# A graph layer's weight stream: undivided and paired tiles in turn, and four pieces of work moved

**Profiler page.** How to read it: one execution, slowest core, us unless ns; L and a number is a source line. 1 busy time by engine, 2 the same in 40 slices (tenths; PEclk the granted TensorE clock), 3 DMA queues, 4 the chain that set the end, 5 groups by cost and what they waited for, 6 DMA issues and landing times.

```text
span 146.0 us, 3832 instructions
## 1 busy us (share of the span) xinstructions
PE 133.4 (91%) x1558; PEld 118.5 (81%) x1558; DVE 105.0 (72%) x205; ACT 53.9 (37%) x158; POOL 76.8 (53%) x76
## 2 busy tenths in 40 slices
PE   5969969999999999999999999999999599999920
PEld 5868959988899999999999997778799598877810
DVE  0457557689999999859255999998899425755462
ACT  3202120177766311111111369996773320153210
POOL 6998898997001910000037065789999997100010
PEclk9999995599999999999999999999999999999995
DMA  5999999999999999999999999999300000000003
GB/s 108 279 313 317 342 347 347 349 349 347 351 351 347 346 329 320 345 345 349 346 348 349 346 346 345 348 350 326 104 4 2 0 4 0 4 0 0 0 0 108
DMA packets 36178, 34.71 MB, mean 238 GB/s; under 512 B 2984, under 2 KB 35952, under 8 KB 36160
## 3 DMA queue, kind: packets, MB, share of 16 engines
q1 hardware_dynamic: 17920, 17.37, 38.8%
q10 hardware_dynamic: 17696, 16.98, 37.8%
q0 software_dynamic: 544, 0.12, 0.5%
HBM read 34.06 MB, written 0.39 MB: 236 GB/s over the span
## 4 chain that ended last, share of the span: by engine, by line
PE 63%; issue 12%; DMA 10%; DVE 10%; ACTq 2%; ACT 1%; POOLq 0%; POOL 0%; DVEq 0%
PE acc L900 42%; PE wide L914 8%; DMA raw<-in_L_gnn_wq 7%; DVE wt L622 4%; PE misc L1004 4%; DVE scratch L711 3%; DMA x_nodes<-in_x 3%; PE wide L953 1%; PE acc L1049 1%; ACTq L306 1%; PE misc L925 1%; PE misc L968 1%; PE acc L980 1%; PE misc L1016 1%; DVE small L687 1%
## 5 line engine op out<-in xcount | busy, mean ns | idle before, releaser
L622 DVE STREAM_TRANSPOSE wt<-raw 128x1024 f32<-128x1024 f32 x56 | 65.9, 1217 | 16.1 <-DMA raw<-in_L_gnn_wq 7.0
L432 POOL TENSOR_TENSOR wa_prod<-gat_w_sb,gat_a_all 128x1024 f32<-128x1024 f32 x14 | 32.2, 2327 | 32.5 <-DMA gat_w_sb<-in_L_gnn_W 23.6
L900 PE MATMUL acc<-xT,wt 128*64 128x96 f32 (+1 forms) x576 | 45.1, 271 | 2.7 <-ACT qT L482 1.4
L900 PEld LDWEIGHTS acc<-xT,wt 128*64 128x64 f32 (+1 forms) x576 | 41.6, 164 | 6.7 <-issue 3.3
L500 ACT ACTIVATE wa_prod<-wa_prod 128x1024 f32<-128x1024 f32 x14 | 14.7, 1053 | 9.3 <-POOL wa_prod L432 7.2
L914 PE MATMUL wide<-wt,vT 128*96 128x256 f32 x64 | 14.5, 380 | 0.0
L900 PE MATMUL acc<-kT,wt 128*64 128x96 f32 (+1 forms) x192 | 13.9, 259 | 0.0
L900 PE MATMUL acc<-qT,wt 128*64 128x96 f32 (+1 forms) x192 | 13.8, 259 | 0.0
L900 PEld LDWEIGHTS acc<-kT,wt 128*64 128x64 f32 (+1 forms) x192 | 12.9, 155 | 0.9
L900 PEld LDWEIGHTS acc<-qT,wt 128*64 128x64 f32 (+1 forms) x192 | 12.9, 155 | 0.8
L1004 PE MATMUL misc<-qT,wt 128*64 128x96 f32 x256 | 11.4, 248 | 1.5 <-DVE qT L728 1.5
(11 more groups left out here) (170 smaller groups left out, 162.0 us busy)
## 6 DMA issues: line engine op xcount, KB each, us to landing
raw<-in_L_gnn_wk SPq DMA_DIRECT2D x8, 256.0 KB, 12.6
raw<-in_L_gnn_wk ACTq DMA_DIRECT2D x8, 256.0 KB, 12.9
raw<-in_L_gnn_wiq SPq DMA_DIRECT2D x8, 256.0 KB, 11.2
raw<-in_L_gnn_wiq ACTq DMA_DIRECT2D x8, 256.0 KB, 11.4
raw<-in_L_gnn_wik SPq DMA_DIRECT2D x8, 256.0 KB, 10.7
raw<-in_L_gnn_wik ACTq DMA_DIRECT2D x8, 256.0 KB, 8.9
gat_w_sb<-in_L_gnn_W SPq DMA_DIRECT2D x8, 256.0 KB, 11.5
gat_w_sb<-in_L_gnn_W ACTq DMA_DIRECT2D x8, 256.0 KB, 11.8
```

Of the source, the lines that this page charges most:

```text
L432: nc.gpsimd.tensor_tensor(wa_prod[:, turn % 2, :], w_cols[:, k, :], gat_a_all[:, side, :], ALU.mult).then_inc(wa_prod_ready, 1)
L622: nc.vector.transpose(o, i).then_inc(wt_ready, 1)
L900: last = nc.tensor.matmul(acc[turn % 2][c:c + PE_COLS[j], j * N:(j + 1) * N], wt[:, slot, at:at + PE_COLS[j]], rhs[:, k, :], start=(k == 0 ...
```

**Timings so far.**

- median of 3 runs: 147.14 us (146.89 to 147.48)
- the profiled execution: 147.74 us, span 146.0 us
- TensorE matmul, weight load busy: 133.4 us (91%), 118.5 us (81%)
- VectorE, ScalarE, GpSimd busy: 105.0, 53.9, 76.8 us
- HBM: 34.06 MB read; 335 to 349 GB/s between 21 and 103 us
- granted TensorE clock: 1.00 of full speed in most stretches, 0.76 between 21 and 35 us

**Reference program.**

```python
q, k, v = x @ wq.T + bq, x @ wk.T + bk, x @ wv.T + bv
q2, k2, v2 = heads(q @ wiq.T + biq), heads(k @ wik.T + bik), heads(v @ wiv.T + biv)   # 16 heads of 64
attn = softmax(einsum('hnd,hmd->hnm', q2, k2) / 8 + mask)          # mask: from the edges and their types
x = layernorm(x + (attn @ v2) @ wo.T + bo)
h = x @ W                                                          # graph attention
al, ar = h @ a[:d], h @ a[d:]
e = exp(-leaky_relu(al[src] + ar[dst], 0.1))
h = segment_sum(e * h[dst], src) / (segment_sum(e, src) + 1e-5)
x = layernorm(x + elu(h))
```

**Patch.** Column products: instead of dividing the first half of every tile into two matmuls of 64 columns and leaving the second half whole (128 columns), even tiles are divided in both halves and odd tiles in none. The projection keeps 64. ScalarE issues its loads of tiles 5 to 10 one place later. The scores stand behind tile 16 instead of 17, and their masks behind the transposes of tiles 17 to 20. ScalarE's `add_up` begins a tile earlier and stays one turn ahead. VectorE evacuates the second oT ahead of its two products.

```diff
     PE_COLS = (64, 128)
+    PROJECT_COLS = 64
...
-    LOADS_AT = {0: (6,), 1: (7,), 2: (8,), 3: (9, 10), 4: (11,), 5: (12,), 6: (13,), 7: (14,), 9: (15,), 10: (16,),
+    LOADS_AT = {0: (5,), 1: (6,), 2: (7,), 3: (8, 9), 4: (10, 11), 5: (12,), 6: (13,), 7: (14,), 9: (15,), 10: (16,),
                 12: (17,), 13: (18,), 14: (19,), 15: (20,), 16: (21, 22), 17: (23,), 18: (24,)}
...
-            for tile in range(3, NRAW):
+            for tile in range(3, NRAW - 1):
                 load(act, tile, ODD_BANDS)
...
-                if tile == 17:
-                    add_up((0,))
+                if tile in (16, 17):
+                    add_up((tile - 16,))
                 if tile == 18:
                     exps(0)
-                    add_up((1,))
+                    add_up((2,))
             exps(2)
             load(act, T_WO + 1, ODD_BANDS)
-            add_up((2,))
+            add_up((3,))
             exps(1)
-            add_up((3,))
+            add_up((4,))
             exps(3)
             load(act, T_WO + 2, ODD_BANDS)
-            add_up((4,))
+            add_up((5,))
             evacuate_probsT((0, 2))
             evacuate_v2(0)
             load(act, T_WO + 3, ODD_BANDS)
-            add_up((5, 6, 7))
+            add_up((6, 7, 8))
             evacuate_probsT((1, 3))
-            add_up((8,))
+            add_up((9,))
             evacuate_v2(1)
-            add_up(range(9, POOL_TURNS))
+            add_up(range(10, POOL_TURNS))
...
-                if tile == 18:
+                if tile == 17:
                     dve.wait_ge(mask_ready, 1)
-                if 18 <= tile < 22:
-                    mask_scores(BANK_ORDER[tile - 18])
+                if 17 <= tile < 21:
+                    mask_scores(BANK_ORDER[tile - 17])
...
             divide_mix(1)
+            evacuate_oT(1)
             products_with_a((6, 7))
-            evacuate_oT(1)
             residual_1(0)
...
-                m, slot = matrix_of(tile), tile % NWT
+                m, slot, cols = matrix_of(tile), tile % NWT, PE_COLS[tile % 2]
...
-                        for c in range(0, P, PE_COLS[j]):
+                        for c in range(0, P, cols):
                             at = k * TR + j * P + c
-                            last = nc.tensor.matmul(acc[turn % 2][c:c + PE_COLS[j], j * N:(j + 1) * N],
-                                                    wt[:, slot, at:at + PE_COLS[j]], rhs[:, k, :],
+                            last = nc.tensor.matmul(acc[turn % 2][c:c + cols, j * N:(j + 1) * N],
+                                                    wt[:, slot, at:at + cols], rhs[:, k, :],
                                                     start=(k == 0), stop=(k == KC - 1))
...
-                if tile == 17:
+                if tile == 16:
                     pe.wait_ge(acc_read, T_WV)
                     pe.wait_ge(keys_compared, len(KEY_GROUPS))
```

More of the change, by code:

```diff
@@ L1001, in project @@
                     for k in range(4 * g, 4 * g + 4):
-                        for c in range(0, P, PE_COLS[0]):
+                        for c in range(0, P, PROJECT_COLS):
                             at = k * TR + j * P + c
-                            last = nc.tensor.matmul(misc[2 + t // 2][c:c + PE_COLS[0], i * N:(i + 1) * N],
-                                                    wt[:, tile % NWT, at:at + PE_COLS[0]], oT[:, k, :],
+                            last = nc.tensor.matmul(misc[2 + t // 2][c:c + PROJECT_COLS, i * N:(i + 1) * N],
+                                                    wt[:, tile % NWT, at:at + PROJECT_COLS], oT[:, k, :],
                                                     start=(i == 0 and k == 0), stop=(k == KC - 1),
```

**Estimate beforehand.** The prediction took TensorE as the limit from its first tiles to the projection. From 147.14 us it subtracted 1.2 for the oT and 0.2 for the tiles' forms, giving about 145.7 us, range 143.9 to 146.7.

**Effect.** The kernel now needs 0.69% less time.

The changed kernel takes 146.30 us (median of 7 runs, 145.71 to 146.63) against 147.14 us (146.89 to 147.97) before: a ratio of 0.9931, 95% interval 0.9905 to 0.9957. That is about 1.0 us faster, inside the forecast range and in the forecast direction. The profiled execution itself took 146.30 us with a span of 144.5 us.

The account below looks back on a forecast made before the run.

Parts of the forecast that it names:

- The term of the oT: Last oT ahead of VectorE's two products: the graph products start 0.4 to 1.5 us earlier, say 1.2 us.
- The premise that TensorE is the limit up to the projection: From first tiles to projection TensorE bounds the kernel, its column products running without a gap at 3.43 us a tile.
- The term of 0.2 us: Column products: tiles wholly in pairs or undivided need fewer changes of form; taken as 0.2 us of gain.
- The feared loss from changing form less often: Column products: changes of form hide 0.15 us a tile; losing half costs up to 1.5 us over twenty tiles; slower 0.08.
- The 148.3 us: Forecast time if half the hidden overlap is lost and the products are too slow to give anything back.
- The moved scores, sums and loads: Scores, masks and ScalarE's sums a tile earlier: about nothing on the path; ScalarE's later load of tile 5: nothing.
- the later load changes nothing in the transfers: ScalarE's later load of tile 5 leaves the transfers in the same order, worth nothing.

**Why the prediction was right, and which step of it failed.**

**The cause.** The kernel is about 1.0 us faster (146.30 against 147.14 us, ratio 0.9931) because VectorE now writes the second half of the attention output's transpose (oT) ahead of two products that nobody was waiting for yet. TensorE had stood still for it for 1.50 us in the middle of the output projection, where nothing else is left to do but the chain to the end. With this one move alone the kernel before took 145.77 us against 147.22 (ratio 0.9902, 0.9874 to 0.9931); with everything but this move it took 147.57 us (1.0022, 0.9997 to 1.0047).

**The term of the oT was right, and near the upper end of its bounds.** The prediction gave this move 0.4 to 1.5 us, 1.2 as likely, in case the two products, put behind oT, would hold the following residual up. They did not: after the change they took 1.51 and 1.90 us, against 1.78 and 2.90 before, and ended under the projection's second half. The next matmuls began the moment TensorE was free (118.84 against 120.28 us). Measured alone the move is worth 1.4 us, 0.2 us more than the likely figure.

**The premise that TensorE is the limit up to the projection was wrong.** It was read from a chain in which TensorE had no gaps from 21 to 103 us. The forms of the tiles (multiplied as two matmuls of 64 columns, or undivided as one of 128) did make TensorE quicker: a divided tile and an undivided one take 2.86 + 3.81 = 6.67 us instead of 6.86 for two of the old form, which is 0.19 us for each of ten such pairs, where the prediction gave the forms 0.2 us in all. With the forms alone the kernel took 147.17 us against 147.22: nothing came through (0.9998, 0.9979 to 1.0018). TensorE was busy for 127.8 us, 2.9 us less than in the kernel where only the oT was moved (130.7 us), which has the old forms and whose trace is at full clock too. Behind tile 4 it waited 2.5 us in the column products for VectorE's transposes, where that kernel did not wait for them, and 1.0 us at the first tile of wiv (tile 20), where that one waited 1.1. VectorE in turn stood for the landings of two tiles of wv, 3.06 and 2.05 us in the changed kernel and 3.10 and 3.42 before.

So the limits lay side by side: before the change, tile 20 was transposed only 0.25 us ahead of its use. And that margin belongs to an execution that the clock had set back: it ran two tiles from 21 us on in 10.11 us, at a mean granted clock of 0.62 between 21 and 30 us, partly at half and partly at full speed, where the trace at full clock has 6.92 us and, with the same forms, a wait of 1.1 us at tile 20. Its mean clock over the span was 0.963; of 29 further runs of that kernel only three were as low, to within 0.001, and nineteen stood at 0.990 or more. The chain names the wait that ended last, not how close the next one was, and it does so for one execution. The term of 0.2 us lay near what came in time by luck: TensorE gained more, and none of it counted.

The Trainium skill, in "Perfetto Trace Analysis", section "Identifying the Most-Contended Engine", says that TensorE's matmul busy share is a poor measure of how close a kernel is to its roofline. No run here measured a roofline; what this case shows is that the share went from 91% to 88% with the forms alone, in part by the clock, and the time stayed.

**The feared loss from changing form less often has the other sign.** The prediction's way to slower took the busy times' overlap of 0.15 us a tile for something hidden at each change of form, to be lost with the changes. Measured, the two tiles became 0.19 us shorter, not longer. The 148.3 us that the prediction set for this case do not come out of its own figures either: 147.14 + 1.5 is 148.6 us, or 148.2 with the least gain of 0.4 us.

**The moved scores, sums and loads: no gain, as forecast, and perhaps a loss.** Scores and masks a tile earlier fill a wait of VectorE that was there anyway: one group of masks now lies ahead of tile 18's landing. The later loads thinned the transfers to 281 GB/s in one slice of 3.6 us; with the loads put back that slice was gone, and the kernel took 145.79 us against the full change's 146.30, but with the same ratio to the kernel before (0.9932 and 0.9931). So the statement that the later load changes nothing in the transfers was wrong in the trace; whether it cost time is not settled.

**What the sum missed** is 0.4 to 0.6 us: 1.4 us were forecast, 0.84 (medians) to 1.0 us (ratio) came. The oT alone gave the 1.4; the rest of the change leaves the kernel at 1.0022 without it. That points to some 0.3 us lost by the rest, but the interval touches no change at all. Whether it is real, and whether the later loads or the moved scores and sums are behind it, stays open; the scores and sums were not tried alone.

**What to carry to other kernels.**

Before you count on a quicker engine, look at how early its operands were ready in the kernel before: a margin of 0.25 us at one tile is all that the engine can gain there while its operands come no earlier, however long its row in the chain. Look at the granted clock of the execution in which you read the margin, too: here the trace with a stretch at 0.62 has no wait for a transpose from 21 us to the projection, and the one at full clock has one of 1.1 us. A wait in the tail, where no stream runs beside, gave back nearly its full length here (1.4 us of 1.50), and it is found by asking of each queue what stands ahead of the operand that another engine is waiting for. Cut several traces at one row that they share: here the part behind it was 44.2 us with the oT written first and 45.4 to 45.9 without, while the part ahead of it only scattered.

**What the runs showed of the hardware that was not expected.**

VectorE's product of two 128x1024 f32 operands took anything from 1.20 to 3.26 us, while GpSimd was working through the same matrix in SBUF. The groups by form of the kernel before, VectorE's product and GpSimd's running sum (count, busy us, mean ns, idle before):

```profile
L711 DVE SCALAR_TENSOR_TENSOR scratch<-gat_w_sb,gat_a_all 128x1024 f32<-128x1024 f32 x2 | 4.7, 2337 | 0.0
...
L436 POOL TENSOR_TENSOR wsum<-wsum,gat_w_sb 128x384 f32<-128x384 f32 x6 | 5.6, 930 | 0.5
```

The same groups of the kernel after:

```profile
L712 DVE SCALAR_TENSOR_TENSOR scratch<-gat_w_sb,gat_a_all 128x1024 f32<-128x1024 f32 x2 | 3.4, 1706 | 0.0
...
L437 POOL TENSOR_TENSOR wsum<-wsum,gat_w_sb 128x384 f32<-128x384 f32 x6 | 7.3, 1220 | 0.5
```

Before, the products met GpSimd's own products and took 2.34 us in the mean; after, they met its sums and took 1.71, while the sums went from 0.93 to 1.22 us. In the three kernels that keep the old order, the sums run behind the products and take 0.93 us each; in the three with the oT first they run beside them and take 1.08 to 1.22. The Trainium skill, in "GPSIMD Engine Reference", section "Specifications", says that GpSimd shares its SBUF interfaces with VectorE and contends with VectorE instructions that have two SBUF inputs. The product is such an instruction, and the numbers fit; no run here took either engine's work away, so the cause is argued and not shown.

TensorE's clock, too, was worth little up to the projection, where TensorE is not the only limit. From 21 to 30 us its mean was 0.62 of full speed in the profile before and 1.00 in that of the kernel in which only the oT was moved: the two tiles (96 records) that begin there took 10.11 us in the one and 6.92 in the other, and yet VectorE's transpose of tile 25 began only 0.48 us earlier (99.59 against 100.07). Just ahead of these tiles TensorE had stood still for 1.43 us in the one and 1.33 us in the other. Over 29 runs of the kernel before, the nine with a mean clock under 0.985 had a median of 147.40 us and the nineteen at 0.990 or more 147.04.
